# Two of the four expert groups split and deepened: three pairs and two single units

### Which function is being tuned?

```python
x = x + L0_attn(layernorm(x))      # linear attention with a cumulated gate, 16 heads
x = x + L0_ffn(layernorm(x))       # 256 -> 1024, gelu, -> 256
x = x + L1_attn(layernorm(x))      # gated linear attention, 4 heads
x = x + L1_moe(layernorm(x))

def L1_moe(h):
    scores = sigmoid(h @ router.T)
    # the better of two groups of four experts, and its two best experts
    g = einsum("th,ehi->tei", h, w_gate); u = einsum("th,ehi->tei", h, w_up)
    y = einsum("tei,eih->teh", silu(g) * u, w_down)
    return einsum("teh,te->th", y, comb) + shared(h)   # comb: two weights per token, else 0
```

### What was edited?

The units form five groups: three pairs, unit 6 and unit 7. A single unit has 15 blocks in 8 steps. The last group has four buffer sets (two of them in space of the attention that has ended) and a ring of seven PSUM banks, three of its own kind and four of the finished attention and shared expert. For unit 7 the residual stays in SBUF (x1): VectorE adds the weighted rows to it, and SP stores each 128 tokens directly. PE forms the expert's column offset once for each block and step, before it waits for the bank. Chains of operations on one engine count on one semaphore instead of two or three. All orders of the second layer are rewritten; in "tail" the letters k, K and J are the steps of units 4 and 5, 6, and 7, and z, Z, Y with g, c, a, s their combination.

```diff
-GROUPS = [(2 * q, 2 * q + 1) for q in range(NU // 2)]
+GROUPS = [(0, 1), (2, 3), (4, 5), (6,), (7,)]
+LAST = len(GROUPS) - 1
+DEPTH = [2] * LAST + [4]
 def step_dmas(q, i):
+    if q == LAST:
+        own = sum(len(step_blocks(q, j)) for j in range(i % DEPTH[q], i + 1, DEPTH[q]))
+        return own + (step_dmas(q - 1, NSTEP[q - 1] - 2 + i % DEPTH[q]) if i % DEPTH[q] < 2 else 0)
     return sum(len(step_blocks(g, j)) for g in range(q + 1) for j in range(i % 2, NSTEP[g], 2) if g < q or j <= i)
-def block_uses(n):
+def block_uses(q):
+    n = NSTEP[q]
+    if q == LAST:
+        rounds = []
+        for t in range(n):
+            rounds += [x for x, there in ((f"G{t + 1}", t + 1 < n), (f"X{t + 3}", t + 3 < n), (f"Y{t - 1}", t >= 1),
+                                          (f"H{t}", True)) if there]
+        return ["X0", "X1", "G0", "X2"] + rounds + [f"Y{n - 1}"]
+        flat_a = [ln["a"][k][:, :, :].rearrange("p k r -> p (k r)") for k in "hl"]
+        for i in range(2):
+            half = slice(i * UT, (i + 1) * UT)
+            for parts, of in zip((blk_xh, blk_xl), flat_a):
+                parts.append(of[:, half].rearrange("p (k r) -> p k r", k=KT))
+            blk_hh.append(oh[:, i, 0:2 * P])
+            blk_hl.append(ol[:, i, 0:2 * P])
+            blk_x.append(qx[:, i, :].rearrange("p (b d) -> p b d", d=D))
+            blk_s.append(t2[:, 0, i * 2 * IE:(i + 1) * 2 * IE])
         blk_y = [hfull[:, s, :].rearrange("p (b d) -> p b d", d=D) for s in range(2)]
+        blk_y += [t3[:, s, :].rearrange("p (b d) -> p b d", d=D) for s in range(2)]
...
+        LAST_RING = [(psC[i], ("l1", NU - 1, f"W{i}")) for i in range(2)]
+        for name in block_uses(LAST - 1)[-3:]:
+            LAST_RING.append((Use("blk", LAST - 1, name).ps, ("blk", LAST - 1, name)))
+        LAST_RING += [(psF[i], ("moe", NU - 1, f"D{i}")) for i in range(2)]
...
-            return (experts[q, b // 8] >> (3 * (b % 8)) & (NE - 1)) * EXPERT
+            return pe.snap((experts[q, b // 8] >> (3 * (b % 8)) & (NE - 1)) * EXPERT, min_val=0,
+                           max_val=(NE - 1) * EXPERT)
 def blk_pe(pe, U, s):
+            if s == "G0":
+                pe.wait_ge(S("moe_tab"), 2 * (q + 1))
+            column = [expert(pe, q, b) for b in blocks] if s[0] in "GY" else None
             use.claim(pe)
...
 def comb_dve(dve, U, s):
+            if q == LAST:
+                Use("moe", u, "D1").emptied(dve)
+                row = x1[:, u % 2, j, :]
+                dve.scalar_tensor_tensor(out=row, in0=a, scalar=w[:, 0, :], in1=row, op0=ALU.mult, op1=ALU.add)\
+                   .then_inc(S("comb0"), 1)
+                dve.wait_ge(S("comb0"), u * NT + j + 1)
+                dve.scalar_tensor_tensor(out=row, in0=b, scalar=w[:, 1, :], in1=row, op0=ALU.mult, op1=ALU.add)\
+                   .then_inc(S("comb"), 1)
+                return
+            def comb_sp(sp, U, s):
+                u, j = GROUPS[LAST][int(s[1:]) // NT], int(s[1:]) % NT
+                sp.wait_ge(S("comb"), u * NT + j + 1)
+                sp.dma_start(out[u, :, j, :], x1[:, u % 2, j, :]).then_inc(S("last_out"), 16)
...
             "l1e": {
-                "pe": "a2 a3 c0 kX0 a4 a5 bxT kG0 kX1 brt kH0 kG1 kY0 a6 kX2 bg kH1 kG2 a7 a8 kY1 kX3 kH2 a9 kG3 "
-                      "kY2 kX4 a10 o0 o1 bps kH3 kG4 a11 o2 kY3 kX5 kH4 o3 bD kG5 a12 kY4 kX6 a13 kH5 c1 a14",
+                "pe": "kX0 a2 kG0 a3 a4 kX1 a5 bxT kH0 kG1 kY0 kX2 brt a6 kH1 bg a7 kG2 kY1 a8 kX3 kH2 kG3 kY2 a9 "
+                      "o0 kX4 a10 o1 kH3 bps a11 o2 o3 kG4 bD a12 c0 kY3 kX5 kH4 a13 kG5 c1 kY4 kX6 a14 kH5",
...
             "l1o": {
-                "pool": "a2 a3 a4 a5 a6 c0 a7 a8 bh a9 a10 bscat0 a11 a12 bscat1 bscat2 a13 bscat3 c1 a14",
+                "pool": "c0 a2 a3 a4 c1 a5 a6 a7 bh a8 bscat0 bscat1 a9 bscat2 a10 a11 a12 a13 bscat3 a14",
...
             "tail": {
-                "pe": "kG6 kY5 kX7 bxT kH6 kG7 brt bg kY6 kX8 kH7 kG8 bps kY7 kX9 kH8 kG9 kY8 kX10 bD kH9 kG10 "
-                      "kY9 kX11 kH10 kG11 kY10 kH11 KX0 kY11 KG0 KX1 KH0 KG1 KY0 KX2 KH1 KG2 KY1 KX3 KH2 KG3 KY2 "
-                      "KX4 KH3 KG4 KY3 KX5 KH4 KG5 KY4 KX6 KH5 KG6 KY5 KX7 KH6 KG7 KY6 KX8 KH7 KG8 KY7 KX9 KH8 "
-                      "KG9 KY8 KX10 KH9 KG10 KY9 KX11 KH10 KG11 KY10 KH11 KY11",
+                "pe": "kG6 kY5 kX7 kH6 kG7 kY6 kX8 kH7 kG8 kY7 kX9 kH8 kG9 kY8 kX10 bxT kH9 kG10 kY9 kX11 brt "
+                      "kH10 kG11 kY10 KX0 kH11 bg kY11 KG0 KX1 KH0 KG1 KY0 KX2 bps KH1 KG2 KY1 KX3 bD KH2 KG3 KY2 "
+                      "KX4 KH3 KG4 KY3 KX5 KH4 KG5 KY4 KX6 KH5 KG6 KY5 JX0 KX7 KH6 KG7 KY6 JX1 KH7 JG0 KY7 JX2 "
+                      "JG1 JX3 JH0 JG2 JX4 JY0 JH1 JG3 JX5 JY1 JH2 JG4 JX6 JY2 JH3 JG5 JX7 JY3 JH4 JG6 JY4 JH5 "
+                      "JG7 JY5 JH6 JY6 JH7 JY7",
...
-                "pool": "bh bscat0 bscat1 bscat2 bscat3 zg0 zg1 zg2 za0 zg3 za1 zg4 za2 zg5 za3 zg6 za4 zg7 za5 Zg0 "
-                        "Zg1 Zg2 Zg3 Zg4 za6 Zg5 Zg6 Zg7 Za0 Za1 Za2 za7 Za3 Za4 Za5 Za6 Za7",
+                "pool": "zg0 zg1 zg2 zg3 bh zg4 bscat0 zg5 bscat1 bscat2 bscat3 zg6 zg7 za0 za1 za2 za3 za4 za5 za6 "
+                        "za7 Zg0 Zg1 Zg2 Zg3 Za0 Yg0 Yg1 Yg2 Yg3 Za1 Za2 Za3",
...
```

More of the change, by code:

```diff
@@ L258, in __init__ @@
             def __init__(self, kind, u, name):
+                self.before = None
+                if kind == "blk" and u == LAST:
+                    i = block_uses(u).index(name)
+                    bank, was = LAST_RING[i % len(LAST_RING)]
+                    self.n, self.ps = i // len(LAST_RING), bank
+                    self.full, self.free = f"full_T{i % len(LAST_RING)}", f"free_T{i % len(LAST_RING)}"
+                    if self.n == 0:
+                        self.before = Use(*was)
+                    return
                 if kind == "blk":
-                    i = NU * len(USES["ffn"]) + 4 * sum(NSTEP[:u]) + block_uses(NSTEP[u]).index(name)
+                    i = NU * len(USES["ffn"]) + 4 * sum(NSTEP[:u]) + block_uses(u).index(name)
                     self.n, self.ps = i // 3, psB[:, i % 3, :]
@@ L279, in claim @@
             def claim(self, eng):
+                if self.before:
+                    self.before.emptied(eng)
                 wait(eng, self.free, self.n)
@@ L583, in l0_act @@
                 use.emptied(act)
-                act.activation(flat(t1[:, :, :]), flat(t1[:, :, :]), ACT.Exp, scale=-1.0).then_inc(S("l0_ez"), 1)
-                act.wait_ge(S("l0_ez"), u + 1)
+                act.activation(flat(t1[:, :, :]), flat(t1[:, :, :]), ACT.Exp, scale=-1.0).then_inc(S("l0_nlg"), 1)
+                act.wait_ge(S("l0_nlg"), 2 * u + 1)
                 act.activation(flat(t1[:, :, :]), flat(t1[:, :, :]), ACT.Ln, bias=1.0).then_inc(S("l0_nlg"), 1)
@@ L593, in l0_act @@
                 use.filled(act)
-                act.activation(flat(t3[:, :, :]), flat(use.ps), ACT.Exp, scale=-1.0).then_inc(S("l0_er"), 1)
-                act.wait_ge(S("l0_er"), u + 1)
+                act.activation(flat(t3[:, :, :]), flat(use.ps), ACT.Exp, scale=-1.0).then_inc(S("l0_lr"), 1)
+                act.wait_ge(S("l0_lr"), 2 * u + 1)
                 act.activation(flat(t3[:, :, :]), flat(t3[:, :, :]), ACT.Ln, bias=1.0).then_inc(S("l0_lr"), 1)
@@ L598, in l0_act @@
                 act.wait_ge(S("l0_clip"), u + 1)
-                act.activation(flat(gg[:, :, :]), flat(t1[:, :, :]), ACT.Exp, scale=-1.0).then_inc(S("l0_gc"), 1)
-                act.wait_ge(S("l0_gc"), u + 1)
+                act.activation(flat(gg[:, :, :]), flat(t1[:, :, :]), ACT.Exp, scale=-1.0).then_inc(S("l0_lg"), 1)
+                act.wait_ge(S("l0_lg"), 2 * u + 1)
                 act.activation(flat(t1[:, :, :]), flat(gg[:, :, :]), ACT.Ln, bias=cst[:, 1:2]).then_inc(S("l0_lg"), 1)
@@ L630, in l0_dve @@
             elif s == "scan":
-                dve.wait_ge(S("l0_nlg"), u + 1)
+                dve.wait_ge(S("l0_nlg"), 2 * (u + 1))
                 for hf in range(2):
@@ L641, in l0_dve @@
                 use.filled(dve)
-                dve.wait_ge(S("l0_er"), u + 1)
+                dve.wait_ge(S("l0_lr"), 2 * u + 1)
                 dve.tensor_tensor(flat(kf[:, :, :]), flat(kf[:, :, :]), flat(use.ps), ALU.mult)\
@@ L645, in l0_dve @@
             elif s == "gate":
-                dve.wait_ge(S("l0_lr"), u + 1)
-                dve.wait_ge(S("l0_lg"), u + 1)
+                dve.wait_ge(S("l0_lr"), 2 * (u + 1))
+                dve.wait_ge(S("l0_lg"), 2 * (u + 1))
                 dve.tensor_tensor(flat(t3[:, :, :]), flat(t3[:, :, :]), flat(t1[:, :, :]), ALU.add)\
@@ L656, in l0_dve @@
                 use.filled(dve)
-                dve.wait_ge(S("l0_gc"), u + 1)
+                dve.wait_ge(S("l0_lg"), 2 * u + 1)
                 dve.scalar_tensor_tensor(out=flat(qp0[:, :, :]), in0=flat(gg[:, :, :]), scalar=GCLIP, in1=flat(use.ps),
@@ L878, in l1_act @@
                 act.wait_ge(S("l1_ab"), u + 1)
```

(122 more changed lines are left out.)

### What did one profiled run look like?

The page is one execution under the profiler, slowest core; times in us unless marked ns, Lnnn a source line. Parts: engine busy times, 40 slices in busy tenths (PEclk is TensorE's granted clock), DMA queues, the critical chain, the costliest instruction groups (busy, mean ns, idle before and its releaser), DMA issues. The chain is left out here.

```text
span 1180.1 us, 20366 instructions
## 1 busy us (share of the span) xinstructions
PE 961.5 (81%) x7028; PEld 759.3 (64%) x7028; DVE 762.6 (65%) x1645; ACT 502.8 (43%) x903; POOL 432.7 (37%) x395
## 2 busy tenths in 40 slices
PE   5689998999999999887686878898888977876640
PEld 3365767776768686666566667777766766765530
DVE  4886666566564756456565669778888878873431
ACT  4353443535262616175232325464544544444430
POOL 1215060606050515143033333324554357532236
PEclk9899999999999999979786879888998998987875
DMA  4260605142332410111001012311435133434445
GB/s 144 64 232 1 229 23 193 49 160 92 126 125 98 145 37 1 50 58 50 36 1 71 1 64 67 121 55 59 141 93 148 41 116 96 134 95 144 130 105 100
DMA packets 83395, 109.01 MB, mean 92 GB/s; under 512 B 6880, under 2 KB 71264, under 8 KB 83296
## 3 DMA queue, kind: packets, MB, share of 16 engines
q1 hardware_dynamic: 72544, 86.73, 21.8%
q0 software_dynamic: 10752, 20.98, 7.2%
HBM read 37.43 MB, written 70.25 MB: 91 GB/s over the span
## 5 line engine op out<-in xcount | busy, mean ns | idle before, releaser
L676 DVE TENSOR_TENSOR am<-psA,sm 128x1024 f32<-128x1024 f32 x64 | 76.7, 1218 | 62.1 <-PE psA L541 56.2
L772 POOL TENSOR_TENSOR hl<-hfull,hh 128x512 fp32r<-128x512 f32 x64 | 82.2, 1286 | 89.2 <-ACT hh L744 89.2
L767 POOL TENSOR_TENSOR x<-x,sm 128x1024 f32<-128x1024 f32 x8 | 22.4, 2805 | 213.5 <-DVE xn_b L367 213.5
L697 POOL TENSOR_TENSOR qx<-qp,sm 128x512 f32<-128x512 f32 x64 | 66.4, 1044 | 56.0 <-DVE qp L658 33.9
L314 PE MATMUL psB<-mh,blk_xh 128*128 x184 | 61.4, 334 | 22.5 <-DVE blk_xl L1459 18.8
L314 PE MATMUL psB<-mh,hh 128*128 128x256 f32 x256 | 73.5, 287 | 0.0
L316 PE MATMUL psB<-mh,hl 128*128 128x256 f32 x256 | 72.0, 281 | 0.0
L315 PE MATMUL psB<-ml,hh 128*128 128x256 f32 x256 | 72.0, 281 | 0.0
L1333 POOL DMA_INDIRECT rows_in<-xn_moe,slot x64 | 63.4, 990 | 21.0 <-issue 17.1
L314 PE MATMUL psB<-xh_b,mh 128*128 128x512 f32 x128 | 56.1, 438 | 17.2 <-DVE xl_b L426 17.2
L739 ACT ACTIVATE hfull<-psB,sm 128x512 f32<-128x512 f32 x64 | 43.8, 684 | 52.7 <-PE psB L316 32.4
(11 more groups left out here) (324 smaller groups left out, 3208.2 us busy)
## 6 DMA issues: line engine op xcount, KB each, us to landing
rows_in<-zero_rows SPq DMA_DIRECT2D x4, 3072.0 KB, 12.6
rows_out<-zero_rows SPq DMA_DIRECT2D x4, 3072.0 KB, 20.5
blk_x<-rows_in SPq DMA_DIRECT2D x92, 128.0 KB, 2.1
rows_out<-hfull SPq DMA_DIRECT2D x92, 128.0 KB
rows_in<-zero_rows SPq DMA_DIRECT2D x2, 2944.0 KB, 11.5
rows_out<-zero_rows SPq DMA_DIRECT2D x2, 2944.0 KB, 18.6
x<-in_x SPq DMA_DIRECT2D x8, 512.0 KB, 4.1
between<-x SPq DMA_DIRECT2D x8, 512.0 KB, 2.6
```

What stands on the lines that cost most here:

```text
L676: dve.tensor_tensor(am[:, 2 * (c % 2):2 * (c % 2) + 2, :].rearrange("p g (h t) -> p (g h) t", h=4), use.ps.rearrange("p g (h t) -> p (g h) ...
L697: pool.tensor_tensor(heads(qx[:, c % 2, :]), bc(qp0[:, hf, c * P:(c + 1) * P], 1, [P, 4, P]), bc(col("hm16", 4), 2, [P, 4, P]), ALU.mult). ...
L767: pool.tensor_tensor(x1[:, p, :, :], x1[:, p, :, :], bc(col("b2", D), 1, [P, NT, D]), ALU.add)\
L772: pool.tensor_tensor(hl[:, j, :], hfull[:, j % 2, :], hh[:, j, :], ALU.subtract)\
```

### What were the times without the change?

| | us |
|---|---|
| median of 3 runs | 1179.51 (1178.15 to 1181.24) |
| profiled execution, its own time | 1181.86 |
| span of its profile | 1180.1 |
| PE busy | 961.5 (81%) |
| DVE busy | 762.6 (65%) |
| ACT busy | 502.8 (43%) |
| POOL busy | 432.7 (37%) |

### What was expected?

It took the closing two-block steps, not any one engine, to set the pace. Savings of 9 us (steps), 10 (gathers), 4 (plain stores) and 6 (guessed, earlier rounds) gave 1179.5 − 29 = 1150 us, range 1127 to 1170.

### Did it help?

The edit cost 0.78% of the run time.

The changed kernel takes 1189.17 us (median of 5 runs, 1185.17 to 1189.79) against 1178.15 us before (5 runs beside them): 1.0078 times as long, 95% interval 1.0054 to 1.0102. It is slower by 0.8%; 1150 us was predicted. The profiled execution has a span of 1187.3 us beside 1180.1.

The account below looks back on a forecast made before the run.

Parts of the forecast that it names:

- The failing step: Tail: unit 6's eight steps move into time when unit 7 is still being routed; fourteen steps end near 1104 us.
- The start: Tail: the fourteen steps begin at about 1027 us, where the tail's loads begin.
- The six steps: Tail, last six steps of units 4 and 5: charged at 5.5 us each.
- Unit 6's eight: Tail, unit 6's steps ahead of unit 7's scatter: eight steps charged at 5.5 us each.
- The pace of 5.5 us: Routed experts' steps: two buffer sets and three banks let a step take 5.5 us, from (1121.16 − 1088.18) / 6.
- The last eight steps: Tail, unit 7's steps with four buffer sets: 4 us each, 32 us, ending at 1133 instead of 1142.6, 9 us saved.
- The overlap: Tail: 3 of the 32 us of unit 7's eight steps overlap with the steps ahead of them.
- The floor of 2.9 us: Queue, unit 7's steps with four sets: four transfers, 2 x 1.47 = 2.9 us a step, as lower bound.
- The end: After the last steps: eight gathers fewer save 10 us, plain stores from SBUF instead of accumulating ones 4 more.
- The rounds ahead: Earlier rounds: the expert's address computed once per block and the new orders save 6 us, a guess.
- The other side, 1192 us: Even rounds: transposes ahead of attention wait for late rows, three lose 10 us each; last eight steps 12 more; slower 0.06.

### Why was the prediction wrong?

**The main cause: the split puts four more steps in a row at the end, and there was no free time for them.** A pair of units needs 23 blocks in 12 steps at worst, two single units 15 each in 8 and 8. With the wider end kept (four buffer sets, seven banks, the residual in SBUF) and only the split undone the kernel took 1160.1 us, against 1189.2 us with the split, or 1187.4 with the split and unit 7 routed as early as before: the split costs 27 to 29 us. With four of unit 6's eight steps left out the kernel with the early routing fell from 1187.4 to 1166.5 us. So about 21 us of it are the four steps, 5.2 us each, close to the 5.6 us that a step took in the kernel before; in the two profiles the steps themselves account for 17.5 us, 4.4 each. The remaining 6 us are not isolated. In that run twelve steps took 65.4 us, the first four of them with two buffer sets; with pairs, where all twelve had four sets, they took 56.2. A split with four sets for unit 6 too was not run.

**The failing step.** The prediction moved unit 6's eight steps "ahead, into time when unit 7 is still being routed", and charged the last six steps of units 4 and 5 and these eight at 5.5 us each, 77 us from 1027, to end near 1104. So the four more steps were in the sum, but it let them fit into time that was thought free. They ended at 1131.0, 27 us later, for three reasons.

- The start, 11.8 us. 1027 is when the queue loads the tenth of the twelve steps of units 4 and 5 (by the order in the code), and not when the first of the last six begins. The sixth step, just ahead of them, was emptied at 1031.2 us in the kernel before and at 1038.8 in the changed one; TensorE's last products of the last attention, which stand ahead of it, ended at 1028.6 and 1035.5.
- The six steps, 2.7 us. They took 35.7 us in the changed kernel, 5.9 each, where 33 were charged.
- Unit 6's eight, 12.5 us. They took 56.5 us, 7.1 each, where 44 were charged. The pace of 5.5 us was read where only steps ran, and charged where they share the engines. One step took 11.3 us, as products of unit 7's shared expert stood ahead of its own on TensorE and waited for GpSimd. Another took 9.1 us: in the queue unit 7's first loads, from 1111.94 us, stand ahead of the store of unit 6's fifth step, which had been ready since 1110.9 and went out at 1120.96. The sixth step's store followed at 1128.10, ready since 1116.4. ScalarE waited for these two buffers to come free, 3.4 us before the seventh step and 4.9 before the eighth.

The trace before showed that steps beside the last attention and the routing are not at 5.5 us: from 1031.2 to 1074.0 us six of them took 42.8 us, where 33 were charged. Moving the routing to where it was before gave no time back (1187.4 us): the steps ahead grew by what the steps behind lost. Even then unit 6's eight took 51.1 us, 6.4 each, and ScalarE's waits for the stores of the last two stayed (3.3 and 6.1 us). What another order of that queue would give was not tried.

**The last eight steps.** The pace was right: 4 us each were predicted, and from the first to the last they came every 3.6 us. The overlap was not: 3 us of them were to overlap with unit 6's, but the first was emptied 8.0 us after unit 6's last. So from there to the end of their stores were 35.1 us, where 29 were predicted, and the group was stored at 1166.2 us instead of 1133, 33 us late, 27 of them since it stands behind the rest. (The floor of 2.9 us, the bare time of the queue's four transfers, leaves out the gaps between them: with pairs and four sets a step took 4.7 us, and TensorE waited for loaded rows.)

**The end.** Right, and a little more: 14 us were predicted for eight gathers fewer and plain stores, and the last step was followed by 22.8 us instead of 39.1, 16.3 less. Behind the last gather it is 9.0 us instead of 14.4.

**The rounds ahead.** The guess of 6 us saved had the wrong sign. With the old orders of these rounds the changed kernel took 1181.2 us, so the new ones cost 8 us beside the split. With pairs the old orders took 1157.6 us and the new ones 1160.1, with intervals that overlap, so there the cost is not shown. In the profiles the stretch from the first step of units 0 and 1 to that of units 4 and 5 grew from 259.9 to 263.4 us, and was 257.8 with the old orders. What the column offsets, formed once, are worth on their own was not tried.

**The other side, 1192 us,** came near the time by the wrong way, and that nearness is luck: it had TensorE wait for scattered rows in the even rounds, and the last eight steps stay at 5.5 us. No wait for loaded rows is among the waits of TensorE that the profile lists from 640 to 1075 us of the kernel after (the kernel before had 5.0 us of them), and the last eight came every 3.6 us. What grew in the rounds are waits for VectorE. Between 722 and 986 us the first kind below grew from 1.8 to 7.4 us, and the second is not in the list of the kernel before, whose line comes first:

```profile
PE psB L314 <- DVE blk_hl L1470: 1.8, 2, 0.9
```

The kernel after:

```profile
PE psB L356 <- DVE blk_hl L1519: 7.4, 4, 2.4
PE accA L898 <- DVE t L1059: 5.6, 4, 1.5
```

The parts together: the wider end with pairs and old orders took 0.98 of the time before (1157.6 us); the split on top, with old orders and unit 7 routed late, 1181.2; the new orders, 1189.2.

### What carries over to other kernels?

Work that moves ahead into a stretch costs nothing only if the stretch has room, and low busy shares are no room where a chain of waits sets the pace: count the steps that will stand in a row and charge each with the time that steps take in that very stretch, with all that runs beside them. Look too at what the order of one queue couples: a store behind another group's loads held back the buffer that a later step needed. Splitting a group that is padded to its worst case adds padded blocks (23 became 15 + 15), so a split for an earlier start has to win more than these cost. When several parts of a change gain and lose, run each alone: here a part worth 2% was hidden under one that took it back.

### What did the runs show of the hardware?

A stall of 3.9 us was followed by 5 us of products at half the pace. In the changed kernel TensorE's products of the shared expert wait behind GpSimd's gathers, which stand ahead of the low part that they need (inner_l, L1363); here is the first product after the wait, and the next.

```profile
1092.51 0.58 PE L356 MATMUL psA<-shared_h,inner_h 128*128 128x256 f32 x1 [3.93 <-POOL inner_l L1363]
1092.89 0.41 PE L357 MATMUL psA<-shared_l,inner_h 128*128 128x256 f32 x1
1093.10 0.41 PE L358 MATMUL psA<-shared_h,inner_l 128*128 128x256 f32 x1
```

Busy time of the stretches around it (the number behind POOL's is the granted clock):

```profile
1084.00:1088.60 4.60, 3.08 (x22) 2.66 (x22) 2.79 (x12) 1.75 (x5) 3.69 (x4) 1.00 0.69 214
1088.60:1092.50 3.90, 0.00 (x0) 0.00 (x0) 0.71 (x2) 0.67 (x2) 3.23 (x4) 0.81 0.61 173
1092.50:1095.30 2.80, 2.79 (x13) 2.79 (x14) 0.00 (x0) 0.00 (x0) 2.07 (x3) 0.50 0.51 161
1095.30:1099.00 3.70, 3.70 (x24) 3.70 (x23) 1.17 (x3) 1.11 (x3) 2.81 (x3) 0.66 0.31 106
```

The granted clock was full, 2.4 GHz, before the stall, and 0.50, 1.2 GHz, behind it, after 3.9 us without a product. The products then started 0.21 us apart (1092.89, 1093.10), and 0.12 us apart again from 1097.93 on. The Trainium skill, in "TensorE: Matmul & The Clock Gate", section "What's actually happening", says that the engine runs throttled by default and activity releases it, with these two levels; the trace agrees. The step with the stall is the one that stretched: unit 6's third step was emptied 11.3 us after its second (1099.43 after 1088.18). How much of that is the clock and how much the products of the shared expert themselves was not separated.
